# Relation rows made inside the edge loop instead of in a stage of their own

## The edit

The diff removes `relation_stage`. Inside the edge loop, VectorE takes a block's sums and computes mean and variance (bn_stats) and a first guess of the inverse root. GpSimd refines the root with three Newton rounds, normalises the block and splits it into bf16 parts. TensorE turns these and makes the 20 products, spread over four steps. ScalarE copies them out of PSUM, copies the node beside them, and issues the stores. `EdgeRest` runs ahead of the loop and adds into `x`. The splitting of the relation weights moves into `ends_stage`. The clearing of `acc` and `wide` moves from GpSimd in `relation_stage` to VectorE in `uncovered_stage`. The loading of the nodes moves into `attention_stage`. Eleven steps of relation work alone follow the loop.

```diff
                 for g, (i, j) in enumerate(parts):
+                    if g == len(parts) // 3:
+                        dve.wait_ge(w_first, 1)
+                        v.tensor_tensor(w_left[:, :], w_raw[:, :], first_w, ALU.subtract)
+                        dve.drain().then_inc(w_left_ready, 1)
+                    if g == 3 * len(parts) // 4:
+                        dve.wait_ge(w_second, 1)
+                        v.tensor_tensor(third_w, w_left[:, :], second_w, ALU.subtract)
...
+                    if g == len(parts) // 6:
+                        act.wait_ge(w_loaded, 32)
+                        nc.scalar.copy(first_w, w_raw[:, :])
+                        act.drain().then_inc(w_first, 1)
+                        nc.scalar.copy(mixed_w[0:D, :], first_w[0:D, :])
+                    if g == len(parts) // 2:
+                        act.wait_ge(w_left_ready, 1)
+                        nc.scalar.copy(second_w, w_left[:, :])
+                        act.drain().then_inc(w_second, 1)
+                        nc.scalar.copy(mixed_w[D:P, :], second_w[D:P, :])
...
+        self.back_ps = [chip.psum[:, (4 + s) * CHUNK + CHUNK // 2:(4 + s) * CHUNK + CHUNK // 2 + P].bitcast(bf16)
+                        .rearrange("p (k c) -> p k c", k=2) for s in range(2)]
+        self.product_ps = [chip.psum[0:BLK, (6 + t) * CHUNK:(7 + t) * CHUNK] for t in range(2)]
...
-    def vector(self, dve):
+    def gpsimd(self, pool):
+        nc, plan = self.nc, self.plan
+        g = nc.gpsimd
+
+        def node(h, s):
+            b = 2 * h + s
+            row = self.x[:, bass.ds(b, 1), :].rearrange("p o d -> p (o d)")
+            mean, var, root = self.mean_var[:, s, 0:1], self.var[:, s, :], self.scale[:, s, :]
+            pool.wait_ge(self.stats_ready, b + 1)
+            pool.nop(nofuse=True)
+            for _newton in range(3):
+                g.tensor_tensor(self.step1[:, :], root, root, ALU.mult)
+                pool.drain()
+                g.tensor_tensor(self.step1[:, :], self.step1[:, :], var, ALU.mult)
+                pool.drain()
+                g.tensor_scalar(self.step1[:, :], self.step1[:, :], -0.5, 1.5, ALU.mult, ALU.add)
+                pool.drain()
+                g.tensor_tensor(root, root, self.step1[:, :], ALU.mult)
+                pool.drain()
+            node = self.node[:, s, :]
+            g.tensor_scalar(node, self.whole[:, s, :], mean, root, ALU.subtract, ALU.mult)
+            pool.wait_ge(self.back, b + 1)
+            pool.nop(nofuse=True)
+            pool.drain()
+            y = self.y[:, s, :, :, :]
+            g.tensor_copy(y[:, 0, 0, :], node)
+            g.tensor_copy(row, node)
+            pool.drain()
+            g.tensor_tensor(self.left[:, :], node, y[:, 0, 0, :], ALU.subtract)
+            pool.drain()
+            g.tensor_copy(y[:, 0, 1, :], self.left[:, :])
+            pool.drain()
+            g.tensor_tensor(y[:, 1, :, :], broadcast(self.left[:, :], 1, 2), broadcast(y[:, 0, 1, :], 1, 2), ALU.subtract)
+            pool.drain().then_inc(self.y_ready, 1)
...
         def take(h, s):
+            b = 2 * h + s
+            if not self.there(b):
+                return
             dve.wait_ge(self.scattered, steps * h + (G * s + 2 * G))
             dve.nop(nofuse=True)
+            row = self.x[:, bass.ds(b, 1), :].rearrange("p o d -> p (o d)")
+            v.tensor_reduce(self.block[:, :], self.sum_ps[s][0:BLK, :].rearrange("p (k d) -> p d k", d=D), AX.X, ALU.add)
+            dve.drain().then_inc(self.added, 1)
+            v.scalar_tensor_tensor(out=self.whole[:, s, :], in0=self.block[:, :], scalar=self.cells.verdict[0:BLK, 0:1], in1=row,
+                                   op0=ALU.mult, op1=ALU.add)
+            dve.drain()
+            v.bn_stats(self.stats[:, :], self.whole[:, s, :])
+            dve.drain()
+            v.bn_aggr(self.mean_var[:, s, :], self.stats[:, :])
+            dve.drain()
+            v.tensor_scalar(self.var[:, s, :], self.mean_var[:, s, 1:2], LN_EPS, None, ALU.add)
+            dve.drain()
+            v.tensor_single_scalar(self.halved[:, :], self.var[:, s, :].bitcast(I32), 1, op=ALU.arith_shift_right)
+            dve.drain()
+            v.tensor_scalar(self.scale[:, s, :].bitcast(I32), self.halved[:, :], -1.0, ROOT_GUESS, ALU.mult, ALU.add)
+            dve.drain().then_inc(self.stats_ready, 1)
+
+        def turned(h, s):
             b = 2 * h + s
-            v.tensor_reduce(self.block[:, :], self.sum_ps[s][0:BLK, :].rearrange("p (k d) -> p d k", d=D), AX.X, ALU.add)
-            dve.drain()
-            v.scalar_tensor_tensor(out=self.sums[:, bass.ds(b, 1), :].rearrange("p o d -> p (o d)"), in0=self.block[:, :],
-                                   scalar=self.cells.verdict[0:BLK, 0:1],
-                                   in1=self.x[:, bass.ds(b, 1), :].rearrange("p o d -> p (o d)"), op0=ALU.mult, op1=ALU.add)\
-                .then_inc(self.added, 1)
+            if not self.there(b):
+                return
+            dve.wait_ge(self.back, b + 3)
+            dve.nop(nofuse=True)
+            if not isinstance(b, int) or b >= 2:
+                dve.wait_ge(self.product, self.quarters * (b - 1))
+                dve.nop(nofuse=True)
+            v.tensor_copy(self.x_t[:, s, :, 0:BLK], self.back_ps[s][:, :, 0:BLK]).then_inc(self.xt_ready, 1)
+        def relate(h, k):
+            if k in (1, 5):
+                turned(h - 1, k // 4)
+            if k == 2:
+                take(h - 1, 1)
...
-        dve.drain()
+        v.tensor_copy(self.ident16[:, :], self.chip.ident[:, :])
+        dve.drain()
+        rest.vector(dve)
         lines(0, 0)
         lines(0, 1)
         dve.sem_inc(self.third_ready, G)
+        dve.sem_inc(self.xt_ready, 2)
         self.stretch(dve, body)
-        h = plan.nb // 2 - 1
-        third_part(h, steps - 1)
-        take(h, 1)
-
-    def scalar(self, act):
+        third_part(plan.nb // 2 - 1, steps - 1)
+        self.tail(relate)
...
+        def relate(h, k):
+            b, q = self.quarter(h, k, 3)
+            if not self.there(b):
+                return
+            half, part = divmod(q, 2)
+            act.wait_ge(self.product, self.quarters * b + q + 1)
+            act.nop(nofuse=True)
+            if part == 0:
+                if isinstance(b, int) and b == 0:
+                    act.wait_ge(self.pad_stored, 32)
+                else:
+                    act.wait_ge(self.out_stored[half], 32 * b)
+                    act.nop(nofuse=True)
+            into = self.out[:, half, part * self.per:(part + 1) * self.per, :]
+            nc.scalar.copy(into[:, :, 0:D], self.product_ps[part].rearrange("p (r d) -> p r d", d=D)).then_inc(self.taken, 1)
+            own = self.x[:, bass.ds(b, 1), :].rearrange("p o d -> p (o d)")
+            nc.scalar.copy(into[:, :, D:2 * D], broadcast(own, 1, self.per))
+            if part == 1:
+                act.drain()
+                rows = self.out_rows[b][half]
+                for at, to in pieces(BLK):
+                    act.dma_start(rows[at:to], self.out[at:to, half, :, :]).then_inc(self.out_stored[half], 16)
...
+        def turn(h, s):
+            b = 2 * h + s
+            if not self.there(b):
+                return
+            pe.wait_ge(self.y_ready, b + 1)
+            pe.nop(nofuse=True)
+            for k in range(2):
+                last = nc.tensor.transpose(self.back_ps[s][:, k, 0:BLK], self.y[:, s, k, :, :].rearrange("p k d -> p (k d)"),
+                                           self.ident16[0:BLK, 0:BLK])
+            last.then_inc(self.back, 1)
+
+        def products(b, q, s):
+            pe.wait_ge(self.xt_ready, b + 3)
+            pe.nop(nofuse=True)
+            if not isinstance(b, int) or 4 * b + q >= 2:
+                pe.wait_ge(self.taken, 4 * b + q - 1)
+                pe.nop(nofuse=True)
+            into, cols = self.product_ps[q % 2], slice(q * CHUNK, (q + 1) * CHUNK)
+            for k in range(PLANES + 1):
+                nc.tensor.matmul(into, self.x_t[:, s, k // PLANES, 0:BLK], self.rel_w[:, k, cols], start=(k == 0), stop=False)
+            nc.tensor.matmul(into, self.x_t[0:D, s, 1, 0:BLK], self.rel_w[0:D, PLANES - 1, cols],
+                             start=False, stop=True).then_inc(self.product, 1)
+
+        def relate(h, k):
+            if k in (0, 4):
+                turn(h - 1, k // 4)
+            b, q = self.quarter(h, k, 2)
+            if self.there(b):
+                products(b, q, 0 if 2 <= k < 6 else 1)
...
+                nc.gpsimd.memset(main.out[:, 0, :, :], 0.0)
+                pool.drain().then_inc(main.out_cleared, 1)
                 rest.gpsimd(pool)
+                main.gpsimd(pool)
...
+                rest.sync(sp)
+                pad = plan.read_blocks * P - plan.n
+                pad_rows = table[plan.n * plan.rel:plan.read_blocks * P * plan.rel].rearrange("(p t r) f -> t p r f", p=pad, t=2)
+                sp.wait_ge(main.out_cleared, 1)
```

(132 more changed lines are left out.)

171 lines of the change are left out of this document (6 added, 165 removed).

## What the kernel has to compute

```python
    def _L2_gnn_ref(x_bk_c, edge_index_batched, W, bn_gamma, bn_beta, bn_mean, bn_var):
        ...
        h = jnp.einsum('ec,oc->eo', e, W)
        ...
        h = h * jax.nn.sigmoid(h)
        x_out = jax.ops.segment_sum(h, row, num_segments=x_bk_c.shape[0])
        return x_out
...
        h = nfeat
        h_proj = jnp.einsum('nd,rde->rne', h, relation_weight)
        t_r = h_proj[etype, src]
        h_r = h_proj[etype, dst]
        att = jnp.sum(t_r * jnp.tanh(h_r + efeat), axis=-1)
...
    x = _layernorm(x + _L2_gnn_ref(x, edge_index, L2_gnn_W, L2_gnn_bn_gamma, L2_gnn_bn_beta, L2_gnn_bn_mean, L2_gnn_bn_var), axis=-1)
    x = _layernorm(x + _L3_gnn_ref(x, edge_attr_64, src, dst, edge_type_32, L3_gnn_relation_weight, L3_gnn_res_w1, L3_gnn_res_w2), axis=-1)
```

## Baseline

| | before |
|---|---|
| device time, median of 3 | 5404.73 us |
| profiled execution: time / span | 5410.17 us / 5408.4 us |
| mean granted TensorE clock | 0.764 of full speed |
| busy over the span: TensorE / VectorE / ScalarE / GpSimd | 71% / 77% / 38% / 30% |
| edge loop, first fetch product / last `e_lines` comparison | 2078.3 / 2867.8 us |
| relation stores, first / last issue | 2965.4 / 3218.0 us |
| first gather of `attention_stage` | 3242.0 us |

### Its profile

How to read it: one execution, slowest core, us unless ns; L and a number is a source line. 1 busy time by engine, 2 the same in 40 slices (tenths; PEclk the granted TensorE clock), 3 DMA queues, 4 the chain that set the end, 5 groups by cost and what they waited for, 6 DMA issues and landing times. The chain is left out here.

```text
span 5408.4 us, 151735 instructions
## 1 busy us (share of the span) xinstructions
PE 3848.2 (71%) x53685; PEld 3301.3 (61%) x53685; DVE 4189.4 (77%) x6976; ACT 2044.7 (38%) x3339; POOL 1608.2 (30%) x1667
## 2 busy tenths in 40 slices
PE   4728888789938867888884985666666666666664
PEld 4627777568837756888882325555555555555554
DVE  7779999556688878999996337777777777777775
ACT  0016666422210014666662433333333333333331
POOL 0020000000000000000001007777777777777770
PEclk9999999789969988999996995555555555555556
DMA  1013323235616636777773986555555555555551
GB/s 34 0 46 133 129 126 133 98 133 219 226 64 221 222 115 183 214 214 213 214 213 93 397 341 149 143 144 141 144 142 142 143 141 143 143 141 145 143 141 18
DMA packets 740003, 830.96 MB, mean 154 GB/s; under 512 B 602168, under 2 KB 610085, under 8 KB 714354
## 3 DMA queue, kind: packets, MB, share of 16 engines
q1 hardware_dynamic: 685942, 719.39, 42.7%
q0 software_dynamic: 53984, 110.54, 8.2%
HBM read 636.82 MB, written 192.88 MB: 153 GB/s over the span
## 5 line engine op out<-in xcount | busy, mean ns | idle before, releaser
L2610 POOL DMA_INDIRECT a_srow<-relations,a_idx x1616 | 1550.7, 960 | 493.9 <-issue 492.7
L2755 PE MATMUL psum<-a_planes,a_hot 128*128 128x64 bf16 x12120 | 755.4, 241 | 57.6 <-DVEq L2636 53.2
L2755 PEld LDWEIGHTS psum<-a_planes,a_hot 128*128 128x128 bf16 x12120 | 685.6, 129 | 109.0 <-issue 81.1
L911 PE MATMUL psum<-lin_planes,lin_counts 125*128 125x192 bf16 x7650 | 670.4, 248 | 11.1 <-ACT lin_counts L848 5.6
L911 PEld LDWEIGHTS psum<-lin_planes,lin_counts 125*128 125x128 bf16 x7650 | 640.2, 99 | 23.8 <-issue 13.9
L2787 PE MATMUL psum<-a_weight,a_srow 128*65 128x40 f32 x3232 | 394.0, 309 | 298.9 <-ACT a_weight L2731 298.9
L749 DVE TENSOR_TENSOR lin_room<-lin_hot_iota,lin_cur 125x1024 bf16<-125x1024 bf16 (+1 forms) x742 | 581.8, 855 | 22.7 <-issue 16.2
L2787 PEld LDWEIGHTS psum<-a_weight,a_srow 128*65 128x65 f32 x3232 | 370.6, 229 | 325.2 <-issue 325.2
L2722 ACT CAST a_planes<-psum 128x768 bf16<-128x768 f32 x202 | 161.4, 799 | 1017.2 <-DVEq L2631 1007.3
L848 ACT CAST lin_counts<-psum 128x500 bf16<-128x500 f32 (+1 forms) x689 | 410.3, 710 | 285.4 <-PE psum L893 281.3
L1987 PE MATMUL psum<-e_now,e_lines 125*128 125x64 bf16 x8100 | 476.4, 193 | 42.9 <-DVE e_lines L1869 40.9
(11 more groups left out here) (418 smaller groups left out, 7034.0 us busy)
## 6 DMA issues: line engine op xcount, KB each, us to landing
e_lines<-edge_keys SPq DMA_DIRECT2D x200, 832.0 KB, 5.1
lin_counts<-count_store SPq DMA_DIRECT2D x100, 1600.0 KB, 6.2
relations<-r_rows SPq DMA_DIRECT2D x49, 2048.0 KB, 6.3
count_store<-lin_counts SPq DMA_DIRECT2D x50, 1600.0 KB, 5.2
a_win<-relations SPq DMA_DIRECT2D x808, 96.0 KB
a_keys<-pair_keys SPq DMA_DIRECT2D x202, 256.0 KB, 4.1
a_ef<-in_edge_attr_dram SPq DMA_DIRECT2D x201, 256.0 KB
a_srow<-relations,a_idx POOLq DMA_INDIRECT x1616
```

The source lines that it names most:

```text
L911: last = self.nc.tensor.matmul(lin.sum_ps[s], lin.counts[0:BLK, s, h, :], lin.planes[0:BLK, h, :], start=(h == 0), stop=(h == plan.nb - 1))
L2610: pool.indirect_dma_start(out=srow[:, b, j, 0:2 * D], out_offset=None, in_=table, in_offset=bass.IndirectOffsetOnAxis(ap=idx[:, b, j:j + 1 ...
L2755: last = nc.tensor.matmul(head_ps[b][:, j * D:(j + 1) * D], hot[:, b, c, j * P:(j + 1) * P], planes[:, b, k, q, c, :], start=(c == 0 and k ...
```

## A guess before measuring

TensorE was to become the loop's limit at 18.7 us a block, in a likely block of 20.2 us. The sum -365 + 30 + 20 + 12 + 8 + 25 + 210 = -60 us gave 5345 us, range 5270 to 5420.

## Timing with the edit

New time over old: 1.0535, so slower.

The kernel after takes 5695.36 us (median of 4 runs, 5679.67 to 5710.29) against 5406.23 us of the kernel before on the same chips: ratio 1.0535 (95% interval 1.0496 to 1.0575), 5.35% slower. The profiled execution took 5710.29 us. The runs lie at 5680 or at 5710 us. In the profiled one the last stage, which the diff does not touch, ran mostly at 1.2 GHz and took 30 us more than in the profile of before; the two lower runs alone are 274 us above before.

A forecast was written before the change was run, and what follows sets the result against it.

The forecast's parts named there:

- Time outside the loop: Outside the edge loop: 365 us removed, of which 30, 20, 12, 8 and 25 us come back, leaving 270 us.
- TensorE's work of a block: Edge loop: 20 added products at 0.22 us, 4.4 us a block; TensorE comes to 18.7 us and becomes the limit.
- Time of a block: Edge loop: likely 20.2 us a block, 4.2 us more than before, or 210 us over the loop.
- all new waits: Edge loop: engines coupled in order meet new waits, above all at the turn; 1.5 us of the 20.2 us block.
- the wait to fear: Edge loop: TensorE stands in order at the turn until GpSimd's some eighteen dependent operations are done, in each block.
- the other case: GpSimd's chain outlasts its step or so: 2 us more a block, 100 us, kernel 5445 us; slower by over 0.2%: 0.21.
- The other engines: Edge loop, per block: VectorE adds about 1.5 us, ScalarE comes to 15.4 us and over, DMA adds 5 us to 12.

## Afterwards

### Why the prediction was wrong

I forecast 5345 us, faster; it was 5695 us, 5.35% slower.

**The main cause.** TensorE runs its instructions in order, and in each of the 50 blocks it stood 5.7 us at the turn of the node parts until GpSimd's chain of 18 small operations was done (284 us in all); then its products ran at the lower clock for a while. With the turn and what hangs on it placed two steps later, and all work kept, the kernel took 5276 us, 2.4% faster than before and 419 us faster than the change. The five kernels that have the relation work in the loop:

| kernel | chain on GpSimd, us | wait of TensorE, us a block | granted clock | block, us | first to last fetch, us |
|---|---|---|---|---|---|
| the change, three Newton rounds | 14.3 | 5.7 | 0.87 | 27.2 | 1338.0 |
| two Newton rounds | 12.8 | 4.1 | 0.90 | 24.8 | 1246.8 |
| one Newton round | 10.1 | 1.5 | 0.99 | 20.7 | 1041.6 |
| turn two steps later | 17.2 | none | 1.00 | 18.8 | 937.1 |
| VectorE's large operations at a thirteenth | 6.8 | none | 1.00 | 18.8 | 930.0 |

A block took 16.0 us before. Of the 27.2 us with the change, TensorE idled 5.8 and was busy 21.4 (473 us busy in a stretch of 600); at full clock and with no wait the same work took 18.8. So the wait costs 5.8 us a block and the lower clock 2.6. A second reading agrees: in the block that was looked at the granted clock was 0.50 for 5.4 us behind the turn, and half of that is 2.7. From first to last fetch the two loops differ by 401 us. The rest of the 419 us lies outside the loop, nearly all of it in the last stage, which differs by 30 us between executions.

**Why the chain was so long.** It takes 6.6 us behind the loop, where VectorE is idle, and 14.3 us inside it. These are GpSimd's first and last operations of the last block, behind the loop of the kernel after:

```profile
3450.13 0.19 POOL L1931 TENSOR_TENSOR e_step<-e_scale 125x1 f32<-125x1 f32 x1 [3.42 <-DVEq L2014]
3450.47 0.19 POOL L1933 TENSOR_TENSOR e_step<-e_step,e_var 125x1 f32<-125x1 f32 x1
...
3456.32 0.43 POOL L1952 TENSOR_TENSOR e_y<-e_left,e_y 125x128 bf16<-125x128 f32 x1
```

Inside the loop an operation on a single column takes 0.8 us instead of 0.19, and ends within 0.06 us of the end of the VectorE operation beside it. With VectorE's large operations cut to a thirteenth, and all else as in the change, the chain took 6.8 us inside the loop, the wait was gone, and the kernel took 5269 us. The Trainium skill, "GPSIMD Engine Reference", 1. Specifications, says that GpSimd shares its SBUF interfaces with VectorE and contends with VectorE instructions in a two-port mode or with two SBUF inputs. The runs agree, and put a number to it: three of VectorE's four operations of a step have two SBUF inputs, and beside all four GpSimd does one operation on a single column in about 0.94 us. Whether the fourth, with one input, ran in a two-port mode was not looked at.

**Why the clock fell.** The granted clock of TensorE was 0.87 in the loop with waits of 5.7 us, 0.90 with waits of 4.1 us (two Newton rounds), 0.99 with waits of 1.5 us (one round) and 1.00 with none. Behind the long wait four products of 512 columns took 1.94 us at a granted clock of 0.50, which is 1.2 GHz; with no wait they took 1.03 us at 1.00, which is 2.4 GHz. The Trainium skill, "TensorE: Matmul & The Clock Gate", Part 1, says that the lower clock is the default and activity releases it; by that rule an idle stretch is paid a second time behind it, and the traces of the loop agree: behind the wait of 5.7 us the lower clock cost 2.6 us more.

**Point by point.**

- Time outside the loop: I forecast a saving of 270 us. Measured: 300.6 us saved behind the loop, 19.7 us added ahead of it and 6 us in the attention stage, so 275 us. The sum was right, partly by luck: ahead of the loop I had forecast 38 us, and behind it the relation work took about 40 us where I had forecast 25, and the uncovered stage 21 where I had forecast 32. The other 30 us of the profiled execution lie in the last stage, which the diff leaves alone and which ran mostly at 1.2 GHz there.
- TensorE's work of a block: forecast 18.7 us, from the spacing of 192-column products scaled to 512 columns. Measured 18.8 us, in the kernel with the later turn. The number is right by luck: the group of five products follows in 1.31 us, 5.2 us a block and not 4.4, with 0.3 for the turn, while fetches and scatters take 3.36 us a step, 13.4 a block, and not the 14.2 of busy time before. (The 82 ns between scatter products come from thirteen in a row in the timeline of before, 1.23 us; the group's row, to which the forecast pointed, gives 49.3 us for 520, or 95 ns each.) That TensorE becomes the limit holds only where it does not wait.
- Time of a block: forecast 20.2 us, 18.7 and 1.5 for new waits. Measured 27.2. This is the step that failed: the loop grew by 545 us and not by 210, because the wait of TensorE for GpSimd's chain, with the slow products behind it, cost 8.4 us a block where at most 1.5 was allowed for all new waits. I named the turn on GpSimd's chain as the wait to fear, but let it into the sum only with what was left of 1.5 us, and priced it at 2 us more a block in the other case. I counted its operations and neither gave them a duration nor set the chain against the time between the statistics and the turn. That time is about 14.3 - 5.7 = 8.6 us, room for the chain alone (6.6 us) but not for it beside VectorE.
- The clock: taken as it was in the loop before, 1.00. It was 0.87. A wait of TensorE was counted once and was paid about one and a half times.
- The other engines: with the later turn the loop moved 290 GB/s at a DMA share of 0.93, 17.5 us a block where 17 was forecast; VectorE was busy 92%, 17.3 us as forecast; ScalarE 77%, 14.6 us where 15.4 was forecast. None set the time, for TensorE was never idle.

My first reading of the result was off in size too: with two rounds I expected 5450 to 5510 us and measured 5587, with one round 5280 to 5360 and measured 5382. I had taken GpSimd's last operations at the 0.24 us that they take while VectorE is itself stalled by the wait. When the wait shrinks, VectorE works again beside them, and with one round they take 0.65 to 1.03 us.

### What to carry to other kernels

Work given to an idle engine is not free if an in-order engine waits for its result: set the chain's length against the steps between its start and the wait, and place the wait late enough; two steps of distance were worth 401 us in the loop here, and left 0.7 us to spare. Price a chain of small GpSimd operations at one for each VectorE operation like these that runs beside it, not at its duration alone. Where the bottleneck is TensorE, look at the clock behind each idle stretch as well as at the stretch: behind waits of 4 and 5.7 us the products ran at the lower clock here, and a wait was paid about one and a half times; behind waits of 1.5 us they hardly did.

### What the runs showed of the hardware that was not expected

- A GpSimd operation on 125x1 f32 takes 0.19 us with VectorE idle and mostly 0.77 to 0.85 us beside VectorE operations of 1.0 us; one on 125x64 with two scalars read from SBUF takes 0.58 us, and 2.0 to 2.8 us beside them. The cost falls almost wholly on GpSimd: VectorE's comparison of the lines took 1.084 us at the median and its subtraction 1.024 us, against 1.079 and 1.017 us in the kernel before, where GpSimd was idle. Single VectorE operations beside GpSimd's work on 64 columns did lengthen, from 1.02 to 1.13 us with the later turn and four in a row by about 0.03 us with one Newton round.
- Waits of TensorE of 1.5 us in every 20.7 us left its clock at 0.99 of full speed; waits of 4.1 us in every 24.8 us lowered it to 0.90.
- In the last stage of the kernel, unchanged, TensorE ran at a mean 0.54 of full speed in the profiled execution of the kernel after, and at 0.71 in that of the kernel before, and the stage took 136.8 instead of 106.6 us. In the row of 5600 to 5640 us TensorE has no idle time at all, and its clock is still 0.50. Work alone did not raise the clock there, unlike in the loop. Why it rises in one execution and not in another was not tried.
